# Another order of the work inside the loop bodies of a software-pipelined transformer block

## The edit

On all four compute engines the pieces of a body are put in another order, and what was the first body becomes a function `opening` that keeps the old order. No piece is changed. Three pieces cross the boundary between two bodies: TensorE's and VectorE's `f_weights` of `m2`, from the end of a body to the next one, after its second score product; and GpSimd's three sums `mix_sum` of `m1`, from the end of a body to the start of the next. The listings of `opening` on three engines, the removed branches for the first body, and the call sites of those engines (`body(0, True, True)` becomes `opening(0)`) are left out; the engines follow one another as GpSimd, TensorE, ScalarE, VectorE.

```diff
...
                     gp.tensor_tensor(mixed[u], acc[:, 0:128], acc[:, 128:256], ALU.add
                                      ).then_inc(S["mixed_ready"], 1)
 
+            def opening(b):
+                normalise(b, 0)
+                normalise(b, 1)
+                keys_and_queries(b + 1)
+
             def body(b, back, front):
                 m0, m1, m2 = 2 * b - 3, 2 * b - 2, 2 * b - 1
+                if real(m1 - 2):
+                    mix_sum(m1 - 2, 0, 2)
+                    mix_sum(m1 - 2, 0, 3)
+                    mix_sum(m1 - 2, 0, 4)
                 if real(m1):
                     ln2(m1)
                 if back:
                     normalise(b, 0)
+                    normalise(b, 1)
                 if real(m0):
                     mix_sum(m0, 1, 2)
-                if back:
-                    normalise(b, 1)
+                    mix_sum(m0, 1, 3)
+                    mix_sum(m0, 1, 4)
                 if front:
                     keys_and_queries(b + 1)
-                if real(m0):
-                    mix_sum(m0, 1, 3)
                 if real(m2):
                     ln2(m2)
-                if real(m0):
-                    mix_sum(m0, 1, 4)
-                if real(m1):
-                    mix_sum(m1, 0, 2)
-                    mix_sum(m1, 0, 3)
-                    mix_sum(m1, 0, 4)
 
             keys_and_queries(0)
-            body(0, True, True)
+            opening(0)
             body(1, True, True)
             with gp.Fori(2, B - 1) as b:
                 body(b, True, True)
...
                               wgu_l[:, h, k, :], h == 0, h == 1)
                 ins.then_inc(S["gu_ps"], 1)
 
+            def opening(b):
+                scores(b, 0)
+                scores(b, 1)
...
             def body(b, back, front):
                 m0, m1, m2 = 2 * b - 3, 2 * b - 2, 2 * b - 1
                 if back:
                     scores(b, 0)
                     scores(b, 1)
+                if real(m2 - 2):
+                    f_weights(m2 - 2)
+                if back:
                     scores(b, 2)
                 if real(m0):
                     f_chunk(m0, 1, 0)
...
                     f_chunk(m0, 1, 1)
                 if front:
                     to_features(b + 1)
+                if real(m1):
+                    f_features(m1, 0)
                 if back:
                     scores(b, 4)
...
-                if real(m1):
-                    f_features(m1, 0)
...
-                if back:
                     scores(b, 5)
+                if real(m0):
+                    f_chunk(m0, 1, 2)
+                if back:
                     scores(b, 6)
                 if real(m0):
-                    f_chunk(m0, 1, 2)
...
+                    f_chunk(m0, 1, 3)
                 if real(m1 - 2):
                     f_inner_T(m1 - 2, 0)
...
-                if real(m0):
-                    f_chunk(m0, 1, 3)
                 if back:
                     scores(b, 7)
-                    probs_T(b, 0, 0, front)
...
-                if real(m1):
-                    f_logits(m1, 0)
                 if real(m0):
                     f_chunk(m0, 1, 4)
-                if real(m1):
+                if back:
+                    probs_T(b, 0, 0, front)
+                if real(m1):
+                    f_logits(m1, 0)
                     f_chunk(m1, 0, 0)
                 if real(m1 - 2):
                     f_down(m1 - 2)
...
                     probs_T(b, 0, 1)
                 if front:
                     project(b + 1)
...
                 if real(m1):
                     f_coefT(m1)
                 if back:
                     values(b, 0)
+                if real(m1):
+                    f_weights(m1)
+                if back:
                     probs_T(b, 1, 0)
                 if real(m1):
-                    f_weights(m1)
...
+                    f_chunk(m1, 0, 1)
                 if front:
                     keys_T(b + 1)
...
-                if real(m1):
-                    f_chunk(m1, 0, 1)
...
+                if real(m1):
+                    f_chunk(m1, 0, 2)
                 if back:
                     probs_T(b, 1, 1)
                 if front:
                     queries_T(b + 1)
...
-                if real(m1):
-                    f_chunk(m1, 0, 2)
                 if real(m2):
                     f_features(m2, 1)
                 if back:
                     values(b, 1)
                 if real(m0):
                     f_inner_T(m0, 1)
-                if real(m1):
-                    f_chunk(m1, 0, 3)
                 if front:
                     project_v(b + 1)
+                if real(m1):
+                    f_chunk(m1, 0, 3)
                 if real(m2):
                     f_logits(m2, 1)
                 if real(m1):
...
                     project_out(b)
                 if real(m2):
                     f_coefT(m2)
-                    f_weights(m2)
 
             pe.wait_ge(S["z_v_copied"], 2)
             to_features(0)
...
                 act.wait_ge(S["m_ps"], n + 1)
                 act.copy(mT_h[:], ps[:, FM, 0:384].rearrange("p (k n) -> p k n", k=3)).then_inc(S["mT_hi_r"], 1)
 
+            def opening(b):
+                z_exp()
+                exps(b, 0)
...
             def body(b, back, front):
                 m0, m1, m2 = 2 * b - 3, 2 * b - 2, 2 * b - 1
...
                 if back:
                     exps(b, 0)
                     exps(b, 1)
+                if real(m0):
+                    f_tanh(m0, 1, 0)
+                if back:
                     exps(b, 2)
                 if real(m0):
-                    f_tanh(m0, 1, 0)
                     f_tanh(m0, 1, 1)
                 if back:
                     exps(b, 3)
...
                     hidden(b + 1)
                 if real(m1):
                     f_hidden(m1, 0)
...
                 if real(m0):
                     f_tanh(m0, 1, 2)
...
                 if back:
                     exps(b, 4)
+                if real(m0):
+                    f_tanh(m0, 1, 3)
                 if real(m1 - 2):
                     f_inner(m1 - 2)
-                if real(m0):
-                    f_tanh(m0, 1, 3)
...
                 if back:
                     exps(b, 5)
                     exps(b, 6)
                     exps(b, 7)
                     split_probs(b, 0, 0)
...
-                if real(m1):
-                    f_route(m1)
...
                 if real(m0):
                     f_tanh(m0, 1, 4)
+                if real(m1):
+                    f_route(m1)
+                    f_tanh(m1, 0, 0)
                 if back:
                     split_probs(b, 0, 1)
                 if front:
                     semantic_k(b + 1)
-                if real(m1):
-                    f_tanh(m1, 0, 0)
-                if front:
                     semantic_q(b + 1)
...
                 if real(m1):
                     f_coefT(m1)
                 if back:
...
                     split_probs(b, 1, 0)
                 if real(m1):
                     f_tanh(m1, 0, 1)
...
                 if front:
                     split_k(b + 1)
                 if back:
...
                     split_out(b, 1)
                 if front:
                     split_v(b + 1)
-                if back:
-                    pooled(b)
                 if real(m2):
                     f_route(m2)
                 if real(m1):
                     f_tanh(m1, 0, 3)
+                if back:
+                    pooled(b)
+                if real(m1):
                     f_tanh(m1, 0, 4)
                 if real(m2):
                     f_coefT(m2)
...
                 ve.wait_ge(S["updf_ready"], n + 1)
                 ve.tensor_tensor(x[:, n, :], x[:, n, :], updf[:], ALU.add).then_inc(S["x_done"], 1)
 
+            def opening(b):
+                z_scores(0)
+                z_scores(1)
...
             def body(b, back, front):
                 m0, m1, m2 = 2 * b - 3, 2 * b - 2, 2 * b - 1
...
                 if front:
                     normed(b + 1)
...
                 if back:
                     maxima(b, 0)
...
-                if back:
                     maxima(b, 1)
+                if real(m2 - 2):
+                    f_weights(m2 - 2, 1)
+                if back:
                     maxima(b, 2)
                 if real(m1):
                     f_norm(m1, b - 1, 0)
...
                 if real(m0):
                     f_chunk(m0, 1, 0)
                     f_chunk(m0, 1, 1)
...
                 if front:
                     split_h(b + 1)
                 if back:
                     inverse_sums(b, 0)
                     maxima(b, 4)
                     maxima(b, 5)
-                if real(m1):
-                    f_split(m1, 0)
+                    maxima(b, 6)
                 if real(m0):
                     f_chunk(m0, 1, 2)
+                if real(m1):
+                    f_split(m1, 0)
```

(213 more changed lines are left out.)

## What the kernel has to compute

```python
h = layernorm(x) * (1 + ca) + sa
q_sem, q_geo, k_sem, k_geo, v = h @ Wq_sem, rope(h @ Wq_geo), ...
scores = (q_sem @ k_sem2.T + q_geo @ k_geo2.T) / sqrt(32) * exp(logit_scale)   # pooled keys, masked
x = x + ga * (softmax(scores) @ v2) @ Wo
h = layernorm(x) * (1 + cb) + sb
topk_p, topk_idx = top_k(softmax(h @ w_router), 4)
basis = silu(h @ w_gate) * (h @ w_up)                                          # 8 blocks of 128
out = sum over the 4 experts of coeff * (mix[expert] . basis) @ w_down
x = x + gb * (out + (silu(h @ shared_gate) * (h @ shared_up)) @ shared_down)
```

## The kernel as it stood

| | before |
|---|---|
| median of 3 runs (lowest, highest) | 774.74 us (766.83, 777.53) |
| the profiled execution, its span | 776.89 us, 775.1 us |
| TensorE matmuls (PE) busy | 699.5 us, 90% of the span |
| VectorE (DVE) busy | 617.8 us, 80% |
| ScalarE (ACT) busy | 373.9 us, 48% |
| GpSimd (POOL) busy | 248.0 us, 32% |
| chain that ended last | PE 65%, DVE 15%, issue 8%, ACT 7% |
| 428 to 466 us, PE busy, DVE busy, granted clock | 36.32 us, 32.84 us, 1.00 |

### Its profile

One profiled execution on the slowest core, in us unless ns is written; L12 is line 12 of the kernel. 1 busy time (PEld: TensorE's weight loads), 2 busy tenths in 40 slices (PEclk: granted clock), 3 DMA queues, 4 the chain that ended last, 5 costly groups with the idle time before them and its releaser, 6 DMA issues.

```text
span 775.1 us, 14121 instructions
## 1 busy us (share of the span) xinstructions
PE 699.5 (90%) x3990; PEld 564.3 (73%) x3990; DVE 617.8 (80%) x1824; ACT 373.9 (48%) x1249; POOL 248.0 (32%) x327
## 2 busy tenths in 40 slices
PE   3989659799999999999999999999999999998976
PEld 0448547587878788787878787877777778887765
DVE  4559583578989898989898989898889898988774
ACT  1653326445555555555554545454545454545321
POOL 1547402122323232323242414142423233333222
PEclk9655758989999999999999999999999999999998
DMA  7523101100010101000101010100010001000000
GB/s 227 173 55 118 51 0 28 41 1 16 9 29 7 29 7 29 7 29 7 29 7 29 7 29 7 29 7 29 7 29 7 29 7 29 7 26 11 15 7 28
DMA packets 23317, 23.86 MB, mean 31 GB/s; under 512 B 2736, under 2 KB 20928, under 8 KB 23232
## 3 DMA queue, kind: packets, MB, share of 16 engines
q1 hardware_dynamic: 23296, 23.60, 10.5%
HBM read 18.79 MB, written 4.80 MB: 30 GB/s over the span
## 4 chain that ended last, share of the span: by engine, by line
PE 65%; DVE 15%; issue 8%; ACT 7%; POOL 2%; DMA 1%; DVEq 1%; SPq 0%; POOLq 0%; ACTq 0%
PE ps L521 18%; PE ps L522 17%; PE ps L523 17%; DVE pT_l L1523 2%; PE ps L704 2%; PE ps L554 2%; ACT probs L1064 2%; PE ps L555 2%; DMA both<-in_L_wmod_dram 1%; DVE nmax L1513 1%; ACT hf L1026 1%; PE ps L688 1%; PE ps L726 1%; POOL rs L463 1%; PE ps L782 1%
## 5 line engine op out<-in xcount | busy, mean ns | idle before, releaser
L521 PE MATMUL ps<-wgu_h,fh 128*128 128x512 f32 x320 | 135.6, 424 | 0.3 <-DVE shared L1601 0.3
L522 PE MATMUL ps<-wgu_l,fh 128*128 128x512 f32 x320 | 127.7, 399 | 0.0
L523 PE MATMUL ps<-wgu_h,fl 128*128 128x512 f32 x320 | 127.3, 398 | 0.0
L1064 ACT ACTIVATE probs<-ps,nmax 128x130 f32<-128x130 f32 x256 | 90.8, 369 | 52.5 <-DVE nmax L1513 52.5
L1101 ACT ACTIVATE both<-ps 128x256 f32<-128x256 f32 x160 | 59.2, 379 | 70.0 <-PE ps L523 70.0
L1610 DVE SCALAR_TENSOR_TENSOR prod<-both,w,ps 128x128 f32<-128x128 f32 x256 | 77.6, 345 | 9.9
L474 POOL TENSOR_TENSOR both<-both,prod 128x256 f32<-128x256 f32 x64 | 47.0, 734 | 107.5 <-DVE prod L1610 107.5
L1597 DVE SCALAR_TENSOR_TENSOR both<-both,ps 128x256 f32<-128x256 f32 x160 | 66.2, 414 | 8.5 <-ACT both L1101 5.2
L523 PEld LDWEIGHTS ps<-wgu_h,fl 128*128 128x128 f32 x320 | 61.1, 191 | 14.8
L521 PEld LDWEIGHTS ps<-wgu_h,fh 128*128 128x128 f32 x320 | 61.2, 191 | 9.7 <-DVE prod L1610 0.6
L522 PEld LDWEIGHTS ps<-wgu_l,fh 128*128 128x128 f32 x320 | 61.2, 191 | 8.2
(11 more groups left out here) (291 smaller groups left out, 1990.8 us busy)
## 6 DMA issues: line engine op xcount, KB each, us to landing
x<-in_L_attn_x_dram SPq DMA_DIRECT2D x4, 1024.0 KB, 7.6
out_dram<-x SPq DMA_DIRECT2D x32, 128.0 KB, 1.7
gate_a<-gates SPq DMA_DIRECT2D x16, 128.0 KB, 3.0
gate_f<-gates SPq DMA_DIRECT2D x16, 128.0 KB, 3.2
both<-in_L_wmod_dram SPq DMA_DIRECT2D x3, 512.0 KB, 7.4
both<-in_L_attn_Wo_dram SPq DMA_DIRECT2D x4, 256.0 KB, 3.8
both<-in_L_ffn_w_gate_dram SPq DMA_DIRECT2D x2, 512.0 KB, 3.9
both<-in_L_ffn_w_up_dram SPq DMA_DIRECT2D x2, 512.0 KB, 3.7
```

The lines of the kernel that those rows point to most:

```text
L521: pe.matmul(out_, lh, rh, start=start, stop=False, **kw)
L522: pe.matmul(out_, lh, rl, start=False, stop=False, **kw)
L523: return pe.matmul(out_, ll, rh, start=False, stop=stop, **kw)
L1064: ins = act.activation(probs[:, h, :], ps[:, A0 + g % 3, NK * s:NK * s + NK], ACT.Exp, bias=nmax[:, h:h + 1], accum_out=psums[:, h:h + 1])
```

## On the chip

Run time went down by 2.6%.

| | before | after |
|---|---|---|
| median (lowest, highest) | 775.5 us (766.83, 777.53; 4 runs) | 753.59 us (752.56, 754.19; 4 runs) |
| the profiled execution, its span | 776.89, 775.1 us | 752.56, 750.7 us |
| VectorE busy, instructions | 617.8 us, 1824 | 584.1 us, 1824 |
| 428 to 466 us: TensorE busy, granted clock | 36.32 us, 1.00 | 37.58 us, 1.00 |
| one body of the loop | 39.51 us | 37.57 us |

The changed kernel is faster: ratio 0.9742, 95% interval 0.9688 to 0.9795, 21.9 us by the medians. The interval is wider than the runs after are apart because the kernel before varies: in a later series of 17 its two shortest executions, 765.98 and 766.69 us, had a mean granted clock of 0.963 and 0.962, the others 0.934 to 0.945. In the loop the clock is at the higher of its two levels, 2.4 GHz, before and after (1.00 in the table).

A forecast was written before the change was run, and what follows sets the result against it. TensorE was taken to bound the bodies; waits of 13.3 and 6.0 us mostly gone give 17 to 18 us, a possible new wait perhaps balanced by saved restarts: 757 us, 8 times in 10 between 745 and 770.

The forecast's parts named there:

- The main cause: VectorE's feature split, 1.83 us behind GpSimd's scaling, makes TensorE wait for the mixed rows; 13.3 us of waits, mostly to go.
- Its sum: TensorE's waits for mixed rows (13.3 us) and copied coefficients (6.0 us) mostly gone: 17 to 18 us.
- What bounds the kernel, and how much there is to win: TensorE bounds the loop bodies, busy 36.32 of 38 us; at most about 1.7 us to win per 39.51 us body.
- The second stalled instruction: VectorE's add at 435 us takes 1.98 us behind GpSimd's scaling; most of its 1.55 us stall should go.
- The second wait: TensorE's wait for copied coefficients at a body's end, 6.0 us; moving routing weights behind two score products covers 0.35 us a body.
- restart time: Some TensorE restart time saved by moving the routing weights, unsized; it may balance a new short wait behind the logits.
- The third wait: TensorE's wait for the low half of the probabilities, 3.4 us; stays, as VectorE still does a norm and key split first.
- A new wait: Logits come within 2.5 us of the next probability transpose, formerly 3.9 us of products between; may take back a part.
- the way to a slower kernel: TensorE waits for VectorE's top four and split behind the logits, over 1 us per body: 780 us; slower, chance 0.05.

## Looking back

### Why the prediction held, and where it was off

The prediction said 757 us, faster, between 745 and 770; the kernel took 753.59 us against 775.5 before. The main cause is the one it named. Its sum was 4 us short, and the range was wide enough to hold that. The shares show best in the length of one body, from one start of the same VectorE instruction to the next (one trace of each kernel, the median of eleven bodies, which agree within 0.1 us):

| what was changed | one body of the loop | TensorE busy in it |
|---|---|---|
| nothing (the kernel before) | 39.51 us | 37.8 us |
| VectorE's feature split alone, behind the third chunk | 38.53 us | 37.8 us |
| the routing weights alone, across the boundary | 38.77 us | 37.5 us |
| both of these | 37.79 us | 37.4 us |
| the whole change | 37.57 us | 37.2 us |
| the whole change, but GpSimd's old order inside a body | 37.48 us | 37.1 us |

Of the 1.94 us that a body lost, the split is 0.98 and the routing weights 0.74, together 1.72; the rest of the new order is 0.22. The steps of the prediction one by one:

- What bounds the kernel, and how much there is to win. It said TensorE, and at most 1.7 us in a body, from its idle time. TensorE it was, but a body became 1.94 us shorter. The bound was too tight: the busy time fell as well, from 37.8 to 37.2 us a body, about half of it with the routing weights alone.
- The main cause: VectorE's split of the features stood still behind GpSimd's scaling of the probabilities and made TensorE wait. This held. With that one instruction moved in the kernel before, and nothing else, the kernel took 762.71 us instead of 774.94, 12.2 us less, and TensorE's wait for the mixed rows fell from 13.3 to 1.9 us; put back in the changed kernel it cost 14.3 us. With GpSimd's scaling cut in four in the old order, the split fell from 1.83 to 0.54 us and the kernel took 9.6 us less, so what held it was the length of GpSimd's instruction.
- The second stalled instruction, the add of the feed-forward update, was named in the same breath. In the loop it was worth nothing: with the split and the routing weights moved, the kernel took 753.07 us while the add still took 1.99 us in each body. In the loop no TensorE work in that order waits for it; the three waits for it (4.5 us) lie behind the loop.
- The second wait, the routing weights at the end of a body, was the term of the sum that was mis-sized. It was priced by the 6.0 us of recorded waits, "mostly gone"; restart time was named, but set off against a new wait. Moved alone it gave 9.1 us. Of the recorded waits 4.9 us went, and 2.1 us more at the start of the next body, where TensorE waited for nothing that the profile shows. TensorE's busy time fell too, by 0.3 us a body. That this is the price of starting again after a stop fits the trace, but no run shows it apart. With 12.2 us that makes 21.3 of the 21.9 us measured, where the sum had 17 to 18.
- The third wait, for the low half of the probabilities, was to stay. It went from 3.4 to 0.4 us. The step overlooked that the norm in front of it was held as well, 0.82 instead of 0.41 us, by one of GpSimd's sums, and that GpSimd's new order moves those sums. With GpSimd's old order in the changed kernel, the 0.81 us and 3.3 us of waits were back.
- A new wait was expected behind the logits, and as the way to a slower kernel over 1 us of it in every body. There was none: in the loop of the changed kernel TensorE waits neither for the top four nor for a split. One grew elsewhere: the same sums of GpSimd now hold the add, and the transposed coefficients wait for it, 10.8 us over the span where it was 4.5. With GpSimd's old order this wait leaves the loop, the third one comes back, and a body is 0.09 us shorter; so this part of the change costs a little.

The outcome in one sentence: of 21.9 us nearly all came from two places, one VectorE instruction that no longer issues behind a 1.90 us GpSimd instruction (12.2 us alone) and the routing weights that no longer stop TensorE at the end of each body (9.1 us alone); the rest of the new order gave 0.22 of the 1.94 us of a body.

### What to carry to other kernels

Where an instruction takes several times its usual duration in the same loop, look at what ran on the other engines and ended just before it did: here one VectorE instruction hid 1.4 us of standing still in each body, counted as busy time, and moving instructions that read PSUM into that stretch won more than half of this change. A stalled instruction is worth only what an engine on the path waits for it, so follow the wait from the bounding engine back before counting it. A wait at the end of a loop body can cost more than its recorded time: here 0.35 us, with 0.16 us at the start of the next body, gave back 0.74 us when other work of the bounding engine was put in front of the product that needs the answer. Where the runs of one kernel lie several us apart, as here, the length of one body in the trace is the finer measure.

### What the runs showed that was not expected

- An instruction with one tensor operand is held too. The norm's scaling, a subtraction and a multiplication by two values per partition from SBUF to SBUF, took 0.82 us when it issued beside one of GpSimd's sums (0.73 us) and 0.41 us when it did not. The Trainium skill, "SBUF — State Buffer", section "Who interferes with whom", lists `tensor_scalar` among the instructions that can contend with GpSimd, in a mode that uses both ports of VectorE. The trace agrees that it is held. That it runs in such a mode no run here shows: free, it takes as long as the split with two inputs of the same size (0.42 us).
- Making GpSimd's work longer made the kernel faster: four instructions of 2.51 us in place of one of 1.90 us gave 9.6 us, because VectorE gets in between two of them.
- VectorE instructions with a PSUM operand kept their durations beside the scaling: the chunk's two steps took 0.42 and 0.60 us at 412 us in the changed kernel, and 0.41 and 0.61 us at 401 us, with no scaling beside them.
